# A recurrent step's state operand in PSUM, its upkeep on ScalarE, and filler matmuls in fold steps

**Profile.** How to read it: one execution, slowest core, us unless ns; L and a number is a source line. 1 busy time by engine, 2 the same in 40 slices (tenths; PEclk the granted TensorE clock), 3 DMA queues, 4 the chain that set the end, 5 groups by cost and what they waited for, 6 DMA issues and landing times. The chain is left out here.

```text
span 1625.2 us, 88737 instructions; the slowest of 8 cores (1613.2 to 1625.2 us)
## 1 busy us (share of the span) xinstructions
PE 1517.2 (93%) x38497; PEld 1177.0 (72%) x38497; DVE 1098.6 (68%) x6552; ACT 558.6 (34%) x3179; POOL 85.4 (5%) x159
## 2 busy tenths in 40 slices
PE   5999998999999999999999999999999999999998
PEld 4887666666778777677767777777777776777777
DVE  3555666568777777878788877767666766666443
ACT  3444444332333332333323332333333333333222
POOL 0000000001100000101010110000000000000000
PEclk9999778689999999999999999999999999999999
DMA  9211333312200001111111110000000000000300
GB/s 283 77 49 49 95 99 108 94 38 68 75 20 4 3 8 29 48 37 41 35 43 33 42 50 23 4 4 4 4 4 4 4 4 4 4 4 3 157 1 14
DMA packets 20934, 67.78 MB, mean 42 GB/s; under 512 B 4928, under 2 KB 7744, under 8 KB 20032
## 3 DMA queue, kind: packets, MB, share of 16 engines
q0 software_dynamic: 9984, 31.47, 6.7%
q1 hardware_dynamic: 10560, 30.65, 5.8%
HBM read 55.29 MB, written 6.82 MB: 38 GB/s over the span
## 5 line engine op out<-in xcount | busy, mean ns | idle before, releaser
L431 PEld LDWEIGHTS bank<-h_parts,late 128*128 128x128 f16 x8192 | 434.2, 96 | 120.3 <-issue 120.3
L431 PE MATMUL bank<-h_parts,late 128*128 128x2 f16 x8192 | 479.3, 165 | 0.0
L434 PE MATMUL bank<-h_parts,late 128*128 128x4 f16 x8192 | 472.8, 165 | 0.0
L434 PEld LDWEIGHTS bank<-h_parts,late 128*128 128x128 f16 x8192 | 439.5, 96 | 0.1
L739 ACT ACTIVATE n_coef<-pre 128x4 f32<-128x4 f32 x512 | 107.0, 209 | 884.8 <-DVE pre L927 884.8
L416 PE MATMUL bank<-late,h_parts 128*2 128x256 f16 x8192 | 322.7, 278 | 77.0 <-DVE h_parts L948 71.5
L934 DVE STREAM_TRANSPOSE turn<-bank 128x128 f32<-128x128 f32 x512 | 162.1, 317 | 247.2 <-PE bank L423 232.1
L423 PE MATMUL bank<-late,h_parts 128*2 128x256 f16 x8192 | 326.1, 280 | 0.0
L416 PEld LDWEIGHTS bank<-late,h_parts 128*2 128x2 f16 x8192 | 151.2, 82 | 213.2 <-DVE h_parts L948 175.1
L423 PEld LDWEIGHTS bank<-late,h_parts 128*2 128x2 f16 x8192 | 197.6, 86 | 38.1 <-DVE h_parts L953 0.4
L948 DVE TENSOR_TENSOR_SCAN h_parts<-h_coef,h_arg 128x32 f16<-128x32 f32 x512 | 114.8, 224 | 142.4 <-ACT h_arg L743 142.4
(11 more groups left out here) (177 smaller groups left out, 1759.3 us busy)
## 6 DMA issues: line engine op xcount, KB each, us to landing
raw<-in_ffn POOLq DMA_DIRECT2D x96, 256.0 KB, 3.1
fold_in<-in_fold SPq DMA_DIRECT2D x16, 576.0 KB, 4.7
late<-tern_scratch SPq DMA_DIRECT2D x3, 2048.0 KB, 13.8
wqk_mem<-in_w_hh SPq DMA_DIRECT2D x4, 768.0 KB, 11.8
wvo_mem<-in_w_ih SPq DMA_DIRECT2D x4, 768.0 KB, 15.7
tern_scratch<-abs_out POOLq DMA_DIRECT2D x24, 128.0 KB, 2.1
tern_scratch<-tern_piece POOLq DMA_DIRECT2D x24, 128.0 KB, 2.1
w_rope_in<-in_w_rope SPq DMA_DIRECT2D x8, 192.0 KB, 4.9
```

The lines of the kernel that those rows point to most:

```text
L431: pe.matmul(n_terms[:, m, 1:5:2], w_low[:, c, RZ + m * P:RZ + m * P + P], h_parts[:, c, 6:7].to_broadcast([P, 2]), start=(m == 0 and c == ...
L434: mm = pe.matmul(n_terms[:, m, 1:5].rearrange("p (i s) -> p i s", i=2), w_high[:, c, RZ + m * P:RZ + m * P + P], h_parts[:, c, 4:6].unsque ...
```

**Old kernel.**

- median time: 1628.58 us
- profiled execution: own time; span of the slowest core: 1626.77 us; 1625.2 us
- spans of the 8 cores: 1613.2 to 1625.2 us
- mean granted TensorE clock, cores: 0.970 (the slowest core) to 0.984
- busy share of the span: PE, DVE, ACT, POOL: 93%, 68%, 34%, 5%
- one attention step, starts in us: first transpose: 900.24
- tanh of r; n scan; tanh of n: 900.79; 901.03; 901.27
- put_n, put_rz on ScalarE: 901.38, 901.48
- first and second state scan: 901.51, 901.65
- low-weight matmuls (L416), state's low part (L953), high-weight matmuls (L423): 901.79, 901.89, 902.23
- n matmuls (L431) begin; next first transpose: 902.76; 902.99

**Computes.**

```python
def cell(h, x):                       # 512 steps, D = 512, one row per core
    gi = x @ W_ih + b_ih
    gh = h @ W_hh + b_hh
    i_r, i_z, i_n = jnp.split(gi, 3, axis=-1)
    h_r, h_z, h_n = jnp.split(gh, 3, axis=-1)
    r = jax.nn.sigmoid(i_r + h_r)
    z = jax.nn.sigmoid(i_z + h_z)
    n = jnp.tanh(i_n + r * h_n)
    h_new = (1.0 - z) * n + z * h
    return (h_new, h_new)
...
x = x + attention(scan(cell, cond_2048, x), ...)    # 16 heads, latent queries and keys, causal
x = x + ffn(cond2(x, ...), ...)                     # ternary weights: sign and limit by mean |W|
```

**Modification.**

`h_arg` moves from SBUF to columns 32 to 63 of `n_bank` in PSUM. Both VectorE operations that wrote the state into `h_arg` and `hist` go to ScalarE, into a new function `keep_state(t)` that runs after the background work `between(t)`; `put_n` goes with them, and `put_rz` stays directly behind the tanh of n. Fillers run in the fourth step of each fold head. The transpose waits for the sums first and then for `rz_put`; its wait for `h_put` goes.

```diff
-    h_arg = sb("h_arg", [P, C, 8])
+    h_arg = n_bank[:, 8 * C:16 * C].rearrange("p (m s) -> p m s", s=8)
...
-            busy = set(range(GI_STEP, GI_STEP + GC * (NT - 1))) | set(range(FOLD_STEP, FOLD_STEP + FOLD_PACE * NH))
+            busy = set(range(GI_STEP, GI_STEP + GC * (NT - 1)))
+            busy.update(FOLD_STEP + FOLD_PACE * head + k for head in range(NH) for k in range(3))
...
                 if t + 1 < T:
+                    put_rz(t + 1)
+
+            def keep_state(t):
+
+                act.wait_ge(h_done, 2 * t + 3)
+                if t + 1 < T:
+                    act.activation(h_arg[:, :, 0:3:2], h_full[:, :, 4].unsqueeze(2).to_broadcast([P, C, 2]), ACT.Copy,
+                                   scale=1.0 / UP).then_inc(h_put, 1)
                     put_n(t + 1)
-                    put_rz(t + 1)
+                act.activation(hist[:, :, t], h_full[:, :, 4], ACT.Copy, scale=1.0 / UP).then_inc(h_kept, 1)
...
+            act.activation(h_arg[:, :, 0:3:2], h0[:].unsqueeze(2).to_broadcast([P, C, 2]), ACT.Copy).then_inc(h_put, 1)
             act.wait_ge(gi_first, 2)
             put_n(0)
             put_rz(0)
             for t in range(T):
                 step(t)
                 between(t)
+                keep_state(t)
...
+                dve.wait_ge(rz_mm, t + 1)
                 dve.wait_ge(rz_put, t + 1)
-                dve.wait_ge(h_put, t + 1)
-                dve.wait_ge(rz_mm, t + 1)
                 dve.transpose(turn[:, 0, :, 1:33], rz_bank[:, 0:P]).then_inc(turned, 1)
...
-                dve.tensor_tensor_scan(flat(h_parts[:]), flat(h_coef[:]), flat(h_arg[:]), 0.0, ALU.mult, ALU.add
+                dve.tensor_tensor_scan(flat(h_parts[:]), flat(h_coef[:]), n_bank[:, 8 * C:16 * C], 0.0, ALU.mult, ALU.add
                                        ).then_inc(h_done, 1)
-                dve.tensor_tensor_scan(flat(h_full[:]), flat(h_coef[:]), flat(h_arg[:]), 0.0, ALU.mult, ALU.add
+                dve.tensor_tensor_scan(flat(h_full[:]), flat(h_coef[:]), n_bank[:, 8 * C:16 * C], 0.0, ALU.mult, ALU.add
                                        ).then_inc(h_done, 1)
                 dve.wait_ge(h_done, 2 * t + 3)
                 dve.tensor_tensor(h_parts[:, :, 4], h_full[:, :, 4], h_parts[:, :, 5], ALU.subtract).then_inc(h_low, 1)
-                dve.tensor_scalar(h_arg[:, :, 0:3:2], h_full[:, :, 4].unsqueeze(2).to_broadcast([P, C, 2]), 1.0 / UP, None,
-                                  ALU.mult).then_inc(h_put, 1)
-                dve.tensor_scalar(hist[:, :, t], h_full[:, :, 4], 1.0 / UP, None, ALU.mult).then_inc(h_kept, 1)
```

More of the change, by code:

```diff
@@ L1137, in _ @@
                              (h_coef[:, :, 4], UP / 2), (h_coef[:, :, 5], 1.0), (h_coef[:, :, 6], 1.0 / LOW),
-                             (h_coef[:, :, 7], 0.0), (h_arg[:, :, 4:8], 0.0), (h_parts[:], 0.0), (rz_bank[:], 0.0)):
+                             (h_coef[:, :, 7], 0.0), (h_parts[:], 0.0), (rz_bank[:], 0.0)):
                 fill = dve.memset(x, value)
@@ L1152, in _ @@
             dve.tensor_scalar(h_parts[:, :, 5], h0[:], UP, None, ALU.mult).then_inc(h_done, 1)
-            dve.tensor_copy(h_arg[:, :, 0:3:2], h0[:].unsqueeze(2).to_broadcast([P, C, 2])).then_inc(h_put, 1)
             dve.wait_ge(h_done, 1)
```

**After the run.** Run time went down by 2.5%.

| | before | after |
|---|---|---|
| median time, us | 1629.51 (4 runs, 1628.46 to 1643.68) | 1588.37 (4 runs, 1586.08 to 1612.78) |
| ratio, 95% interval | | 0.9745 [0.9723, 0.9767], about 41 us less |
| profiled execution: own time; span | 1626.77; 1625.2 us | 1586.99; 1585.5 us |
| spans of the 8 cores, us | 1613.2 to 1625.2 | 1578.4 to 1585.5 |
| mean granted clock of the cores | 0.970 to 0.984 | 0.992 to 0.997 |

A forecast was written before the change was run, and what follows sets the result against it. The serial recurrence sets the time: 512 steps of 2.8 us at full clock, each a loop TensorE, transposes, tanh, scan, TensorE. 15 + 7 + 11 - 9 = 24 us less gives 1604 us, range 1582 to 1626 us.

The forecast's parts named there:

- operand in PSUM: Loop: tanh of n 45 ns shorter into PSUM, first state scan 15 ns longer; net 30 ns x 512 = 15 us less.
- VectorE relieved: VectorE loses two small operations, about 0.15 us, behind the state; only steps with background work gain, 7 us.
- clock: Fold steps, 140 to 380 us: some 22 us lost at low clock; fillers in every fourth step give back half, 11 us.
- late puts: ScalarE puts n_terms behind background work in even fold steps: 28 steps x 0.34 us = 9 us more.
- The order of the two waits: The two waits ahead of the transpose, swapped: priced at nothing.
- The way to the other side: Tanh gains nothing, scans pay 15 to 30 ns, clock stays low, puts cost over 9 us: about 1648 us; slower 0.09.

**Why the prediction was right in direction and too small.**

The forecast was 1604 us, 24 us less, by a sum of 15 (operand in PSUM) + 7 (VectorE relieved) + 11 (clock) - 9 (late puts). Measured were 1588 us, 41 us less. The main cause of the outcome is the filler matmuls: with them alone in the old kernel the time fell by 25 us (to 1604.6 to 1609.7 us), and with them alone taken out of the new one it rose by some 20, to 1606 to 1610 us. Taken one after the other, the parts moved the recurrence's end (the start of the 512th step's first transpose, median of the 8 cores) by 14.4 us (fillers), 7.0 (the upkeep on ScalarE), 4.2 (the order of the waits) and 9.0 (the operand in PSUM), 34.6 in all. The slowest core gained more than that, because it had the most half clock.

- **The clock, predicted 11 us: the term that was mis-sized.** The loss was put at some 22 us on the slowest core, from 12 steps in 40 us at a granted clock of 0.66 against 14.2 at 1.00. That was near: this core took 204.6 us for its 64 fold steps, and with the fillers alone no core took more than 177.7, 27 us less. The step that failed is that fillers in the one fold step in four without an extra product give back half. They gave it all back: the fold stretch is at 1.00, and the most half clock that any core has fell from 92 us to 14. The forecast gave no reason for the half; it feared that late puts would leave TensorE idle instead, but TensorE's idle of 0.8 us became 0.2. The trace of the kernel before shows what TensorE did before the clock fell. Of the 70 falls to 1.2 GHz in the fold on the 8 cores, 69 begin between the third fold step's transpose and the one after the fourth's, where TensorE had no extra product and sat idle for 0.8 us. There were 128 such gaps, so about every second one brought a fall. After the change there is no fall in the fold. The price can be read from the cores of one execution: 92.2 us of half clock gave a span of 1625.2 us, 44.4 us gave 1613.2, so about 0.25 us for each. The time is that of the slowest core, and that one gained most. The Trainium skill, in "TensorE: Matmul & The Clock Gate", section "What's actually happening", says that the throttled state is the default and activity releases it; the falls at the one empty step and their absence with fillers agree.

- **The operand in PSUM, predicted 15 us: about 9 us.** Of its two prices one was too high and one was not there: the tanh gained 29 ns and not 45, and the scan lost nothing where 15 ns were feared (199 to 195 ns). The 45 came from comparing a tanh into SBUF with a copy of half its size into PSUM; at the same size and function, copies of 128x4, the place makes 32 ns (196 against 164). The net, 33 ns in a plain step, came out as the 30 of the forecast. Multiplying it by all 512 steps was the error: with the operand put back in SBUF the recurrence ended 9.0 us later, where 512 x 33 ns would be 17. Steps held by other work pass on less of it; those with `rotate` on VectorE, for one, took 2.771 against 2.765 us. The Trainium skill, in "ScalarE: Activation LUTs", section "Step-by-step: what each stage is for", calls PSUM the lower-latency destination of an activation; the trace agrees, with 181 against 210 ns. The Trainium skill, in "Perfetto Trace Analysis", section "Optimizing Scalar/DVE Operations", gives VectorE about 125 ns of access overhead on PSUM against 60 on SBUF; the scans here show no such cost with one of two operands in PSUM.

- **VectorE relieved, predicted 7 us: 7.0 us, for the reason given in part, and the exact hit is luck.** Adding the move of the two small operations to the fillers alone brought the recurrence's end from 1477.2 to 1470.2 us. As forecast, steps with background work on VectorE gained: the 56 steps with `rotate` hold 4.7 us. But the forecast gave plain steps nothing, since VectorE waits there, and they gained 16 ns each (2.749 to 2.733 us), as the transpose starts sooner behind the sums. Whether that comes from one wait less or from the two operations was not tried apart. The figure is also net of the late puts.

- **The late puts, predicted 9 us against: about 3 us, by the traces alone.** The wait and the way it is passed on were right, its size was not. ScalarE's copy of the n terms, behind absolute values and a copy of weights, let the n matmuls start 0.06 us later than in a plain step after a copy of 384 columns and 0.16 us after one of 512, not 0.34 us. These steps took 2.758 and 2.864 us against 2.700, and there are 14 and 13 of them: 2.9 us. The 36 gate-input steps lost nothing to it: they took 2.86 us with the puts behind the background work or ahead of it. No run isolates the late puts. Put ahead of the background work, together with the copy of the state, they cost 30 us more, most of it in steps with a softmax exponent, so of these two orders the change chose the cheap one. The put of the n terms directly behind the tanh, as in the kernel before, was not tried with the rest of the change.

- **The order of the two waits, predicted 0: 3.8 us at the recurrence's end, within the scatter of the time.** It starts the transpose 70 ns sooner behind the same matmuls, and TensorE's n matmuls hide it in plain steps. Steps behind the attention projection gained 72 ns.

So the sum came out too small mainly by the clock (25 where 11 stood), and the errors of the PSUM term and of the late puts, 6 us each, cancelled.

The way to the other side, a tanh that gains nothing and a clock that stays low, did not come about in either half.

**What to carry to other kernels.**

Where the granted clock falls in a periodic kernel, line the falls up with the iterations: if they begin at the one iteration in which TensorE has nothing extra to do, try fillers in that one. Here the whole loss came back, on the slowest core most. Before a gain on the loop is multiplied by the number of steps, count the steps in which something else ends last. Here 33 ns on 512 steps gave 9 us. A join of two paths needs both lengths: VectorE's scan for n waits for the tanh of r, counted from the transpose, and for the n matmuls, counted from their own start. The two stood 14 ns apart, so letting the transpose start 99 ns sooner was worth 13.

**What the runs showed of the hardware.**

- The order of two waits ahead of a VectorE instruction changes its start. With the late one (the matmuls) first and the one long satisfied second, the transpose started 53 ns after the modelled end of the last matmul; with the late one second, 123 ns. The kernel before, with two satisfied waits and then the late one, and two more small VectorE operations in the step, had 152 ns. What makes the difference inside the engine was not tried.
- An activation of 128x8 f32 took 181 ns into PSUM and 210 into SBUF, and a copy of 128x4 164 ns into PSUM and 196 into SBUF. A scan of 128x32 with an operand in PSUM took 195 ns, from SBUF 199.
- The half clock needed no long pause: one gap of 0.8 us in every fourth step of some 2.8 us, over 64 steps, brought most of the 44 to 92 us of it that the cores of the kernel before show. Not each gap did: 128 gaps, 69 falls. With 0.6 us of filler matmuls in them no fall began there.
